# Unread products in TensorE's waits at the head and the tail of an adaptive-norm attention and expert kernel

## The chip, the cores and the metric

The kernel runs on one core of a Trainium2 chip. A time is device microseconds for one execution of the whole program; the time of a kernel is the median of its runs.

## What is computed

Eight batches (rows) of 512 tokens with 128 features. For each row, in the order of the reference (cut):

```python
h = layernorm(x) * (1 + ca) + sa
x = x + ga * attn(h)              # linear attention, 16 heads of 8, see below
h = layernorm(x) * (1 + cb) + sb
x = x + gb * ffn(h)

def attn(x):
    q, k, v = rope(silu(x @ Wq)), rope(silu(x @ Wk)), x @ Wv
    out = (tril(q @ k.T)) @ v     # no softmax
    out = out * sigmoid(x @ Wg1 @ Wg2)
    return layernorm(out) @ Wo

def ffn(x):
    x = x + softmax_attention(layernorm(x))      # 16 heads of 8
    return x + expert(layernorm(x))              # one of 8 experts by argmax, 128 -> 512 -> 128, gelu
```

## The kernel before

It is written engine by engine; the engines meet at semaphores. Rows go through a software pipeline: while row i is in its softmax attention (64 max products, 64 shifted score products with their exponentials, and the weighted values), the branch that prepares row i + 1 (`branch`) and the linear attention of row i + 2 (`inputs`) are woven in, and the finish of row i - 1 too. An order written out by hand in slots (the names in capitals, `T_X_AT`, `QKV_AT`, `T_H_AT` and so on) says at which slot each piece is issued; `Stage.go_on(slot)` runs a stage's generator up to that slot. Each engine runs the same slots.

On TensorE the program starts with the modulation matmuls (L948 to L954), then `inputs(0)` alone, then `branch(0)` with `inputs(1)`, then row 0's softmax with `branch(1)`, `outputs(0)` and `inputs(2)`, a loop over the middle rows, and the last rows written out; the last is `finish(B - 1)` alone. In the first two of these calls there is little or no softmax work beside the stages: row 0's max products start at slot 67 of the second call. Behind the last finish come the experts: 40 tiles of 128 tokens, gathered by expert.

The pieces that matter, by line: L961 is one of four 128x128 f32 transposes (`transpose_tiles`), used for the normed x, the queries and keys, the gated attention, the normed attention, the normed h, y, and the second norm. L1020 is the q/k/v projection of 128 tokens (t = 0 to 3), whose result ScalarE takes (L816 to L818) and VectorE turns to SiLU (L1377). L1027 is the gate. L977 is a unit of the linear attention (four matmuls of a K = 64 half), masked by VectorE (L1345); GpSimd spreads the queries into `q_blocks` (L663) for it. L994 to L1003 are an attend. L1053 is the out projection, L1065 the key and query projection of the softmax attention, L1137 a max product, reduced by VectorE (L1518). In the finish, L1083 transposes y back, L1108 is the projection, L1118 the router's logits, L1124 and L1125 count the tokens of each expert. L1227 transposes the first expert tile.

`aux[:, 1, :]` is 512 bf16 columns of zeros, set by GpSimd at the start; VectorE writes `ident_b` (L1529) and `aux[:, 0, :]` (L1531) after its first variances. Bank 2 of PSUM is written by the shifted scores (from slot 97 of the second call) and by the experts' first matmul, and by nothing else.

Of the kernel before, what the change touches and what calls it, by code (L numbers as in the profile page):

```python
# [75 lines left out]
def is_row(row, n):  # L76

    return isinstance(row, int) and row == n
# [69 lines left out]
def build(nc, a, out, scratch, slots):  # L148
    B, S, D = a["x"].shape
# [7 lines left out]
    with ExitStack() as ctx:  # L157
        def sb(name, shape, dt=F32):
            return ctx.enter_context(nc.sbuf_tensor(name, shape, dt))

        def sem(name):
            return ctx.enter_context(nc.semaphore(name))
# [4 lines left out]
        def const(name):  # L167
            s, n = TABLE[name]
            return table[:, s:s + n]
# [15 lines left out]
        ident_b = sb("ident_b", [P, P], BF16)  # L185
# [49 lines left out]
        aux = sb("aux", [P, 2, S], BF16)  # L235
# [51 lines left out]
        bank = ctx.enter_context(nc.psum_tensor("bank", [P, 8, S], F32))  # L287
# [5 lines left out]
        prepared = sem("prepared")  # L293
# [53 lines left out]
        aux_ready = sem("aux_ready")  # L347
# [597 lines left out]
        def _(pe):  # L945
            mm = nc.tensor.matmul
# [9 lines left out]
            def tile(T, t):  # L956
                return T[:, t * P:(t + 1) * P]

            def transpose_tiles(b, src, signal):
                for t in range(NT):  # L960
                    last = nc.tensor.transpose(tile(bank[:, b, :], t), src(t), ident)  # L961
                last.then_inc(signal, 1)
# [18 lines left out]
            def attend(row, c, core):  # L981

                if c >= 1 or not is_row(row, 0):
                    pe.wait_ge(gated, row * NT + c)
                if c == 0 and core is not None:
                    pe.wait_ge(y_ready, core * HG + 2)
                if c == 1:
                    pe.wait_ge(state_masked, row * (NT - 1) + 1)
                elif c >= 2:
                    pe.wait_ge(state_ready, row * (NT - 2) + c - 1)  # L990

                pe.wait_ge(unit_taken, row * UNITS + 2 * (c + 1))
                if c >= 1:
                    mm(bank[:, 5, 0:P], state[:, c - 1, :], tile(qT, c), start=True, stop=False,  # L994
                       skip_group_check=True)
                for n in range(4):
                    for q in range(HG):
                        last = mm(bank[QR * q:QR * (q + 1), 5, 0:P], v_heads[:, c, q, QR * n:QR * (n + 1)],  # L998
                                  scores_m[:, c % 2, q, n, :],
                                  start=c == 0 and n == 0, stop=n == 3, skip_group_check=True)  # L1000
                if c < NT - 1:

                    last = mm(bank[:, 5, P:2 * P], rot[:, c, P:2 * P], v[:, c, :], start=True, stop=True)  # L1003
                last.then_inc(attn_mm, 1)

            def inputs(row, core):

                b = 6
                yield T_X_AT
                pe.wait_ge(norm_ready, row * LNS + LN_X + 1)  # L1010
                if not is_row(row, 0):
                    pe.wait_ge(rest_ready, row * 2)
                transpose_tiles(b, lambda t: norm[:, t, :], transposed)
                for t in range(NT):
                    yield QKV_AT[t]
                    if t == 0:
                        pe.wait_ge(hT_ready, row * 3 + 1)
                    if t >= 2:
                        pe.wait_ge(silu_ready, row * NT + t - 1)
                    mm(bank[:, b + t % 2, 0:3 * P], tile(pT, t), attn_w[:, 0:3 * P], start=True, stop=True)\  # L1020
                        .then_inc(qkv_mm, 1)
                yield GATE_AT
                if is_row(row, 0):
                    pe.wait_ge(prepared, PREPARED)
                    pe.wait_ge(zeroed, 4)
                pe.wait_ge(silu_ready, row * NT + NT - 1)
                mm(bank[:, b, :], attn_w[:, 3 * P:4 * P], pT[:, :], start=True, stop=True).then_inc(gate_mm, 1)  # L1027
                yield T_QK_AT
                pe.wait_ge(rot_ready, row + 1)
                pe.wait_ge(gate_ready, row + 1)  # L1030
                transpose_tiles(b, lambda t: rot[:, t, 0:P], q_transposed)
                yield T_QK_AT + 1
                transpose_tiles(b + 1, lambda t: rot[:, t, P:2 * P], k_transposed)

                for at, c, n in sorted([(UNITS_AT[2 * c + n], c, n) for c in range(NT) for n in range(2)] +
                                       [(ATTENDS_AT[c], c, 2) for c in range(NT)]):
                    yield at
                    if n == 2:
                        attend(row, c, core)
                    else:  # L1040
                        if c == n == 0:
                            pe.wait_ge(kT_ready, row + 1)
                        unit(row, c, n)
                yield LN_ATTN_AT - 1
                pe.wait_ge(gated, row * NT + NT)
                transpose_tiles(6, lambda t: tile(attnT, t), attn_transposed)
                yield T_ATTN_AT
                pe.wait_ge(norm_ready, row * LNS + LN_ATTN + 1)
                transpose_tiles(7, lambda t: norm[:, t, :], transposed)
                yield OUT_AT  # L1050
                pe.wait_ge(hT_ready, row * 3 + 2)
                for t in range(NT):
                    last = mm(tile(bank[:, 6, :], t), tile(pT, t), attn_wo[:, :], start=True, stop=True)  # L1053
                last.then_inc(out_mm, 1)

            def branch(row):
                yield T_H_AT
                pe.wait_ge(norm_ready, row * LNS + LN_H + 1)
                transpose_tiles(7, lambda t: norm[:, t, :], transposed)

                for part in range(2):
                    yield KEY_AT[part]
                    if part == 0:
                        pe.wait_ge(hT_ready, row * 3 + 3)
                    mm(bank[:, 6 + part, :], msa_w[:, (1 - part) * P:(2 - part) * P], hT[:, :], start=True, stop=True)\  # L1065
                        .then_inc(qkproj_mm, 1)
# [12 lines left out]
            def transpose_y(row, g, b):  # L1079

                pe.wait_ge(yT_ready, row * HG + g + 1)
                for t in range(NT):
                    last = nc.tensor.transpose(tile(bank[:, b, :], t), tile(yT[:, g], t), ident)  # L1083
                last.then_inc(y_transposed, 1)
# [13 lines left out]
            def finish(row, has_next):  # L1098

                yield HEAD  # L1100
                transpose_y(row, HG - 1, 4)
                yield P_AT
                pe.wait_ge(y_ready, row * HG + HG)
                transpose_tiles(4, lambda t: y[:, t, :], p_transposed)
                yield PROJ_AT
                pe.wait_ge(pT_ready, row * 2 + 1)
                for t in range(NT):
                    last = mm(tile(bank[:, 4, :], t), tile(yzT, t), proj_w[:, :], start=True, stop=True)  # L1108
                last.then_inc(proj_mm, 1)
                yield T2_AT  # L1110
                pe.wait_ge(norm2_ready, row + 1)
                if has_next:
                    pe.wait_ge(shiftT_ready, row * HG + HG + 2)
                transpose_tiles(5, lambda t: rows[:, t, Z], p_transposed)
                yield LOGITS_AT
                pe.wait_ge(pT_ready, row * 2 + 2)
                for t in range(NT):
                    last = mm(bank[:, 5, t * E:(t + 1) * E], tile(yzT, t), router_w[:, :], start=True, stop=True)  # L1118
                last.then_inc(logits_mm, 1)

                yield COUNT_AT
                pe.wait_ge(routed, row + 1)
                flat = onehot[:, :, :].rearrange("p t e -> p (t e)")
                mm(bank[:, 5, P:P + NT * E], const("causal"), flat, start=True, stop=True)  # L1124
                mm(bank[:, 5, 2 * P:2 * P + NT * E], const("ones"), flat, start=True, stop=True).then_inc(counted, 1)  # L1125
# [117 lines left out]
            def down(n, r, is_first):  # L1243
# [7 lines left out]
                              start=t == 0, stop=t == HT - 1)  # L1251
                last.then_inc(down_mm, 1)

            pe.wait_ge(experts_ready, 2)
            pe.wait_ge(w_loaded, 32)
            transpose_z(0, 0)
# [387 lines left out]
```

## Time and profile before

| | us |
|---|---|
| median of 3 runs | 968.75 (968.21 to 969.64) |
| the profiled execution | 969.27 |
| its span, first to last instruction | 967.4 |
| mean granted TensorE clock of the span | 0.934 |
| busy: TensorE, VectorE, ScalarE, GpSimd | 772.1, 643.3, 507.6, 297.2 |

Times inside the profile count from the span's start. The granted clock is the share of 2.4 GHz that TensorE was given; it has two levels, 0.50 (1.2 GHz) and 1.00, and a stretch's figure is the mean of them. The busy time of TensorE has modelled ends. Idle time of an engine that is not on the chain which ends last costs nothing.

### The profile page before, as it was taken

To read this page: it belongs to the slowest core of one execution; us is meant where nothing else is said; L and a number is where in the kernel's file an instruction comes from. 1 tells how busy PE (TensorE), PEld (TensorE's weight loads), DVE (VectorE), ACT (ScalarE), POOL (GpSimd) and SP (SyncE) were. 2 spreads that over 40 slices of the span, in tenths; PEclk is the share of its full clock that TensorE was granted. 3 is DMA by queue.
4 is the path that set the end of the run, shared out by engine and by line. 5 is a ranking of instruction groups with operands and counts; after the bars stand their busy time and mean duration, and the time that the engine had idled before them with its cause. 6 is when DMAs were issued, how large, how long until landed. Compare 5 with 4: busy or idle time off the path is not lost.

```text
span 967.4 us, 16938 instructions
## 1 busy us (share of the span) xinstructions
PE 772.1 (80%) x4951; PEld 358.8 (37%) x5027; DVE 643.3 (66%) x1580; ACT 507.6 (52%) x1026; POOL 297.2 (31%) x317
## 2 busy tenths in 40 slices
PE   4635778897899789978997899799976889718996
PEld 1322342333333333433243333333332233217996
DVE  2433797488867986798679768967795487043453
ACT  2114028635763576357636763676365656615663
POOL 2523403402360236024503350335032002033564
PEclk9766799999899989999999999999999999958998
DMA  3204101301240125013300420042004201184441
GB/s 106 90 12 137 46 12 59 103 24 34 78 136 16 33 96 126 4 33 108 117 13 20 141 85 22 11 150 76 22 2 164 55 23 61 24 261 112 124 130 52
DMA packets 64906, 70.58 MB, mean 73 GB/s; under 512 B 8627, under 2 KB 56392, under 8 KB 64864
## 3 DMA queue, kind: packets, MB, share of 16 engines
q1 hardware_dynamic: 60960, 60.85, 21.6%
q0 software_dynamic: 3328, 8.41, 2.4%
q10 hardware_dynamic: 576, 0.79, 0.3%
q8 instruction: 22, 0.36, 0.2%
q14 instruction: 20, 0.16, 0.1%
HBM read 35.96 MB, written 23.84 MB: 62 GB/s over the span
## 4 chain that ended last, share of the span: by engine, by line
issue 33%; PE 28%; POOL 15%; DVE 11%; ACT 9%; another core or an unknown queue 1%; DMA 1%; POOLq 1%; SPq 1%; ACTq 0%; DVEq 0%
PE bank L1183 6%; PE bank L1137 5%; DVE negmax L1518 4%; PE bank L1167 4%; PE bank L977 4%; POOL out L774 4%; POOL rstd L646 3%; ACT exps L898 3%; POOL q_blocks L663 3%; PE bank L1020 2%; ACT norm L798 2%; PE bank L961 2%; PE bank L998 2%; DVE scores_m L1345 1%; DVE stats L1320 1%
## 5 line engine op out<-in xcount | busy, mean ns | idle before, releaser
L898 ACT ACTIVATE exps<-bank 128x512 f32<-128x512 f32 x512 | 292.4, 596 | 243.1 <-PE bank L1167 178.3
L1518 DVE TENSOR_REDUCE negmax<-bank 128x1 f32<-128x512 f32 x512 | 333.9, 683 | 94.9 <-PE bank L1137 85.6
L1137 PE MATMUL bank<-k_packed,q_pairs 128*128 128x512 bf16 x503 | 198.6, 399 | 52.5 <-DVE negmax L1518 45.9
L1167 PE MATMUL bank<-q_pairs,k_packed 128*128 128x512 bf16 x446 | 174.1, 392 | 28.7 <-ACT exps L898 18.3
L646 POOL TENSOR_TENSOR rstd<-vareps,minus_half 128x4 f32<-128x4 f32 x40 | 40.8, 1019 | 439.3 <-DVE vareps L1334 439.3
L1183 PE MATMUL bank<-exps,vones 128*32 128x512 f32 x1024 | 139.9, 617 | 5.8 <-ACT yT L903 5.3
L1137 PEld LDWEIGHTS bank<-k_packed,q_pairs 128*128 128x128 bf16 x512 | 49.5, 97 | 226.1 <-DVE negmax L1518 156.1
L1167 PEld LDWEIGHTS bank<-q_pairs,k_packed 128*128 128x128 bf16 x512 | 50.4, 101 | 131.7 <-ACT exps L898 85.0
L1345 DVE TENSOR_TENSOR scores_m<-bank,table 128x1024 f32<-128x1024 f32 x64 | 78.2, 1224 | 31.3 <-PE bank L977 30.8
L977 PE MATMUL bank<-q_blocks,kT 64*128 64x512 f32 x256 | 75.2, 671 | 7.0 <-DVE scores_m L1345 4.9
L663 POOL TENSOR_TENSOR q_blocks<-qT,table 128x1024 f32<-128x1024 f32 x32 | 59.7, 1896 | 20.8 <-ACT qT L825 20.8
L774 POOL DMA_INDIRECT out<-x,q_blocks x40 | 41.5, 1038 | 20.8 <-POOL pauses L639 18.5
L1249 PE MATMUL bank<-exps,yT 128*128 x320 | 43.9, 280 | 1.1 <-ACT yT L931 1.0
L1239 PE MATMUL bank<-vones,silu_qk 128*128 128x128 f32 x320 | 44.7, 285 | 0.0
L1429 DVE RECIPROCAL recip<-bank 128x16 f32<-128x16 f32 x32 | 8.0, 251 | 53.0 <-PE bank L1083 53.0
L961 PE MATMUL bank<-table,norm 128*128 128x128 f32 x96 | 17.9, 318 | 31.3 <-ACT norm L798 25.6
L1239 PEld LDWEIGHTS bank<-vones,silu_qk 128*128 128x128 f32 x320 | 40.5, 199 | 0.8 <-issue 0.4
L699 POOL TENSOR_TENSOR tanh_qk<-silu_qk,table 128x512 f32<-128x512 f32 x16 | 24.6, 1557 | 52.7 <-DVE silu_qk L1377 52.7
L798 ACT ACTIVATE norm<-x,offset,rstd 128x128 f32<-128x128 f32 x64 | 26.3, 482 | 26.0 <-POOL offset L649 26.0
L1249 PEld LDWEIGHTS bank<-exps,yT 128*128 128x128 f32 x320 | 39.0, 192 | 2.3 <-issue 2.1
L1586 DVE COPY silu_qk<-exps 128x512 f32 x40 | 17.1, 428 | 33.3 <-PE bank L1239 29.8
L889 ACT ACTIVATE shiftT<-bank 8x512 bf16<-8x512 f32 x32 | 18.4, 575 | 38.8 <-PE bank L1156 38.7
(165 smaller groups left out, 1038.5 us busy)
## 6 DMA issues: line engine op xcount, KB each, us to landing
k_packed<-packed_rows SPq DMA_DIRECT2D x32, 256.0 KB, 2.8
q_pairs<-packed_rows SPq DMA_DIRECT2D x128, 64.0 KB, 2.5
q_blocks<-slots SPq DMA_DIRECT2D x40, 192.5 KB, 2.4
packed_rows<-parts SPq DMA_DIRECT2D x24, 256.0 KB
packed_rows<-parts SPq DMA_DIRECT2D x8, 384.0 KB
packed_rows<-parts SPq DMA_DIRECT2D x24, 128.0 KB
x<-in_x SPq DMA_DIRECT2D x8, 256.0 KB, 2.9
rows<-modulation SPq DMA_DIRECT2D x8, 256.0 KB, 8.4
```

Of the source, the lines that this page charges most:

```text
L646: nc.gpsimd.tensor_tensor(rstd[:, k], vareps[:, k], minus_half[:, :], ALU.pow).then_inc(root_ready, 1)
L663: nc.gpsimd.tensor_tensor(q_blocks[:, c], qT[:, c * P:(c + 1) * P].unsqueeze(1) .broadcast_to([P, HEADS // 2, P]), const("half_mask").unsq ...
L774: pool.indirect_dma_start(out_rows, bass.IndirectOffsetOnAxis(ap=z_in[:, r, TOKEN].bitcast(U32), axis=0), y_tile[:, r % 4, :], None, bound ...
L898: nc.scalar.activation(exps[:, w % EXP_RING, j, :], bank[:, 2 + m % 2, :], ACT.Exp, scale=SCALE).then_inc(exp_ready, 1)
L977: last = mm(bank[:, b + half, :].rearrange("p (h n) -> p h n", n=P), tile(kT[on, :], c), q_blocks[on, c, HJ * n:HJ * (n + 1), :], start=Tr ...
L1137: mm(bank[:, a % 2, :], tile(q_pairs[:, g, j], t), k_part(g, j), start=True, stop=True)\
L1167: mm(bank[:, 2 + m % 2, :], tile(k_part(g, j), t), q_pairs[:, g, j], start=True, stop=True).then_inc(s2_mm, 1)
L1183: last = mm(bank[QR * j:QR * (j + 1), 4, on], vones[:, t, HJ * g + j, :], exps[:, w % EXP_RING, j, on], start=t == part == 0, stop=t == NT ...
L1239: last = mm(tile(bank[:, 2 + r % 2, :], t), tile(w1_tile[:, r % 2], t), zT[:, r % 2, :], start=True, stop=True)
L1249: last = mm(bank[:, 6 + r % 2, 0:P], tile(geluT[:, r % 2], t), w2[:, bass.ds(e, 1), t, :].rearrange("p a n -> p (a n)"), start=t == 0, sto ...
L1345: V.tensor_tensor(scores_m[:, c % 2].rearrange("p (a b) j n -> p b a j n", b=2)[:, n], bank[:, b:b + 2, :].rearrange("p a (j n) -> p a j n ...
L1518: V.tensor_reduce(negmax[:, g, j, t:t + 1], bank[:, a % 2, :], AX, ALU.max, negate=True)\
```

## The change

A helper issues n products of a bf16 identity with 512 columns of zeros into bank 2. They carry no semaphore and nobody reads them. They are put ahead of TensorE's waits: in `inputs(0)` and `inputs(1)`, `branch(0)`, the finish of the last row, and ahead of the experts. In all 233 products. The first use also waits for `ident_b` and `aux`. `alone` is true for rows 0 and 1 outside the loop.

```diff
+            def keep_busy(n):
+                for _ in range(n):
+                    mm(bank[:, 2, :], ident_b[:, :], aux[:, 1, :], start=True, stop=True)
             def inputs(row, core):
                 b = 6
+                alone = is_row(row, 0) or is_row(row, 1)
                 yield T_X_AT
+                if is_row(row, 0):
+                    pe.wait_ge(prepared, 1)
+                    pe.wait_ge(aux_ready, 2)
+                    keep_busy(8)
+                elif alone:
+                    keep_busy(8)
                 pe.wait_ge(norm_ready, row * LNS + LN_X + 1)
...
                 for t in range(NT):
                     yield QKV_AT[t]
+                    if alone and t != 1:
+                        keep_busy(3)
...
                 yield T_QK_AT
+                if alone:
+                    keep_busy(20)
                 pe.wait_ge(rot_ready, row + 1)
...
+                        if is_row(row, 0):
+                            keep_busy(8 if c == n == 0 else 0)
                         if c == n == 0:
                             pe.wait_ge(kT_ready, row + 1)
...
                 yield T_ATTN_AT
+                if is_row(row, 0):
+                    keep_busy(17)
                 pe.wait_ge(norm_ready, row * LNS + LN_ATTN + 1)
                 transpose_tiles(7, lambda t: norm[:, t, :], transposed)
                 yield OUT_AT
+                if is_row(row, 0):
+                    keep_busy(4)
                 pe.wait_ge(hT_ready, row * 3 + 2)
...
             def branch(row):
                 yield T_H_AT
+                if is_row(row, 0):
+                    keep_busy(50)
                 pe.wait_ge(norm_ready, row * LNS + LN_H + 1)
...
                     if part == 0:
+                        if is_row(row, 0):
+                            keep_busy(4)
                         pe.wait_ge(hT_ready, row * 3 + 3)
...
                 yield P_AT
+                if is_row(row, B - 1):
+                    keep_busy(5)
                 pe.wait_ge(y_ready, row * HG + HG)
...
                 yield PROJ_AT
+                if is_row(row, B - 1):
+                    keep_busy(4)
                 pe.wait_ge(pT_ready, row * 2 + 1)
...
                 yield T2_AT
+                if is_row(row, B - 1):
+                    keep_busy(20)
                 pe.wait_ge(norm2_ready, row + 1)
...
                 yield COUNT_AT
+                if is_row(row, B - 1):
+                    keep_busy(7)
                 pe.wait_ge(routed, row + 1)
...
+            keep_busy(40)
             pe.wait_ge(experts_ready, 2)
             pe.wait_ge(w_loaded, 32)
             transpose_z(0, 0)
```

## Rows read from the trace of the kernel before

**Rows 1.** Windows: length, busy us (x count) by engine, granted clock, DMA.
```profile
0.00:130.00 130.00, 72.46 (x443) 34.10 (x449) 58.62 (x148) 24.07 (x60) 41.55 (x39) 0.79 0.24 73
...
130.00:840.00 710.00, 608.05 (x3778) 239.06 (x3846) 533.97 (x1266) 427.64 (x870) 198.97 (x189) 0.97 0.21 62
...
57.40:59.60 2.20, 0.00 (x0) 0.00 (x0) 0.00 (x0) 1.50 (x4) 0.48 (x2) 0.50 0.00 0
```

**Rows 2.** Timeline of TensorE, 0 to 130 us: start, us, line, [idle before, releaser].
```profile
17.39 1.12 PE L961 MATMUL bank<-table,norm 128*128 128x128 f32 x4 [6.86 <-ACT norm L798]
19.45 5.11 PE L1020 MATMUL bank<-attn_w,pT 128*128 128x384 f32 x8 [0.95 <-ACT pT L792]
...
31.48 1.97 PE L961 MATMUL bank<-table,rot 128*128 128x128 f32 x8 [5.31 <-POOL rot L655]
35.41 6.23 PE L977 MATMUL bank<-q_blocks,kT 64*128 64x512 f32 x16 [1.96 <-POOL q_blocks L663]
...
49.67 1.13 PE L977 MATMUL bank<-q_blocks,kT 64*128 64x512 f32 x4
...
59.61 1.11 PE L961 MATMUL bank<-table,norm 128*128 128x128 f32 x4 [4.85 <-ACT norm L798]
61.59 2.08 PE L1053 MATMUL bank<-attn_wo,pT 128*128 128x128 f32 x8 [0.87 <-ACT pT L792]
77.56 1.12 PE L961 MATMUL bank<-table,norm 128*128 128x128 f32 x4 [13.89 <-ACT norm L798]
79.55 3.78 PE L1065 MATMUL bank<-hT,msa_w 128*128 128x512 f32 x4 [0.87 <-ACT hT L792]
85.13 1.09 PE L961 MATMUL bank<-table,norm 128*128 128x128 f32 x4 [1.81 <-DVE rest L1421]
...
99.22 1.12 PE L961 MATMUL bank<-table,rot 128*128 128x128 f32 x4 [5.17 <-POOL rot L655]
...
101.40 1.06 PE L1137 MATMUL bank<-k_packed,q_pairs 128*128 128x512 bf16 x2
...
103.96 2.08 PE L977 MATMUL bank<-q_blocks,kT 64*128 64x512 f32 x4
```

**Rows 3.** Timeline of TensorE, 844 to 875 us.
```profile
844.45 0.66 PE L961 MATMUL bank<-table,y 128*128 128x128 f32 x4 [0.68 <-DVE y L1431]
845.80 1.16 PE L1108 MATMUL bank<-proj_w,yzT 128*128 128x128 f32 x8 [0.69 <-ACT yzT L868]
852.69 1.12 PE L961 MATMUL bank<-table,rows 128*128 128x128 f32 x4 [5.73 <-ACT rows L798]
854.67 1.88 PE L1118 MATMUL bank<-router_w,yzT 128*128 128x8 f32 x8 [0.87 <-ACT yzT L874]
857.96 0.63 PE L1124 MATMUL bank<-onehot,table 128*128 128x32 f32 x2 [1.41 <-DVE onehot L1474]
...
874.76 0.45 PE L1227 MATMUL bank<-table,q_blocks 128*128 128x128 f32 x1 [15.74 <-DMA q_blocks<-slots]
```

**Rows 4.** Timeline of TensorE, 799 to 804 us, at full level.
```profile
799.85 0.95 PE L1118 MATMUL bank<-router_w,yzT 128*128 128x8 f32 x8
...
803.04 0.39 PE L1137 MATMUL bank<-k_packed,q_pairs 128*128 128x512 bf16 x1
803.27 0.38 PE L1167 MATMUL bank<-q_pairs,k_packed 128*128 128x512 bf16 x1
```

**Rows 5.** Timeline, all engines, at 14 us.
```profile
14.31 0.43 DVE L1531 CAST aux<-table 128x512 bf16<-128x512 f32 x1
```

**Rows 6.** Timeline of TensorE at 24 us: one projection, alone.
```profile
23.65 0.91 PE L1020 MATMUL bank<-attn_w,pT 128*128 128x384 f32 x2
```

**Rows 7.** Timeline of VectorE at 109 us.
```profile
109.10 1.22 DVE L1345 TENSOR_TENSOR scores_m<-bank,table 128x1024 f32<-128x1024 f32 x1 [0.60 <-PE bank L977]
```

**Rows 8.** Timeline of GpSimd at 101 us: two of four block products.
```profile
101.04 3.75 POOL L663 TENSOR_TENSOR q_blocks<-qT,table 128x1024 f32<-128x1024 f32 x2 [1.88 <-ACT qT L825]
```

**Rows 9.** DMA issues, 840 to 880 us: count, KB, us to landing.
```profile
exps<-in_w SPq DMA_DIRECT2D x1, 0.5 KB, 16.1
```

## The prediction

> **What bounds the kernel now.** I read the windows over three parts of the span first. The middle part (130 to 840 us) is the pipelined loop: VectorE has work in 534 of 710 us, TensorE in 608, and the granted clock is already 0.97 of full. The head (0 to 130 us) is another thing: the column says 0.79, and TensorE is busy in only 72 us [rows 1]. The chain of waits through the head is a single dependent line for two batches (norm, transpose, projection, SiLU, rotation, attention, norm), in which TensorE, ScalarE, VectorE and GpSimd take turns. So a shorter TensorE step in the head is worth its whole length, and the loop behind it only starts earlier. The tail (840 to 875 us) is such a line again.
>
> Then TensorE's timeline, for level and idle. Four transposes take 1.12 us at 59.61, where the column says 0.50 (1.2 GHz) for the stretch before [rows 1, 2], and 0.66 us at 844.45, at full level (2.4 GHz) [rows 3]. The four at 17.39 take 1.12 as well: the chip is at the lower level there too, whatever the column says ahead of its first recorded change. The idle gaps in brackets say how long each wait lasted and who ended it: 5.31, 4.85, 13.89 and 5.73 us are the long ones [rows 2, 3]. These are the places where the clock falls, and where the products go.
>
> **The price of a product.** Same shape and type as the max-score product of L1137. At full level two starts in a row lie 0.23 us apart (803.04, 803.27) [rows 4]; I take 0.216, since at half level two take 1.06 us, which is a lone one's 0.63 or so and a start-to-start of 0.43 [rows 2]. The modelled end of a matmul lies about 0.2 us after the moment at which the engine takes the next one, so a product train may fill the idle time plus 0.2 us. Filling is free up to there; beyond it, the train delays the real work, since TensorE takes its matmuls in order. Trains at full / half level: 3: 0.65 / 1.3, 4: 0.86 / 1.7, 8: 1.7 / 3.4, 17: 3.7 / 7.3, 20: 4.3 / 8.6, 50: 10.8 / 21.5.
>
> **Step 1, start to the end of row 0's projections.** The first train has a wait of its own, for `aux`, ready at 14.74 [rows 5] when only the transposes of 17.39 are queued behind it: it never ends last. TensorE is at half level, so 8 products last until 18.2, and the transposes start there and not at 17.39: +0.8. TensorE is then busy from 14.8 on instead of 17.39, so the level rises sooner than before, I take it about at the first projection. Two of its matmuls then take 0.91 and not 1.65 us [rows 2, 6]. But the trains of 3 cost: ahead of t = 2 the train (0.65) just fits beside the SiLU of t = 0; ahead of t = 3 TensorE has no idle time to give at full level, so it is late by about 0.65. Walking it through with the old ScalarE and VectorE durations, the last SiLU comes 5.8 us after the first projection against 6.3 before, and that projection itself starts at 20.2 instead of 19.45. Net +0.3. Bounds: -0.5 (full level by the transposes) to +2.1 (half level until shortly before 23.65 as now; each train of 3 is then 1.3 us).
>
> **Step 2, rotation wait.** 20 products (4.3) in 5.31 + 0.2: free. The query transposes save 1.12 - 0.66 = 0.46.
>
> **Step 3, row 0's units.** 8 products (1.7) fit beside ScalarE's copy and the first block product (1.96 idle [rows 2], and 0.4 more from faster transposes). The level then holds, and a unit (four L977) takes 1.13 and not about 2.08 us [rows 2]. The start is then set by VectorE's masking of 1.22 us a unit [rows 7]: units 0 to 3 are masked 6.1 us after the first starts, and walking on to unit 7 with attends between gives 14.9 us from the first L977 to the last masked unit, against 16.7 now (35.41 to 50.80 [rows 2] and a mask). -1.8. Bounds -0.9 (half lost to VectorE) and -2.4.
>
> **Step 4, row 0's norm and out projection.** 17 products (3.7) in 4.85 + 0.2 leave 1.4 idle; I take the level as held. Transposes -0.46. 4 products (0.86) in 0.87 + 0.2: free. L1053's eight take 2.08 at half, the same shape 1.16 at full [rows 2, 3]: -0.92.
>
> **Step 5, the long wait before row 0's branch.** 50 products last 10.8 of 13.89 + 0.2 us: some 3.2 us stay idle. In the kernel before the wait of 4.85 us began at 59.61 - 4.85 = 54.76, and the clock is 0.50 from 57.40 on at the latest [rows 1, 2]: it had fallen after at most 2.6 us without a matmul. So I take it that the level falls around here, either in the wait or in the burst behind it. Then the train of 4 at half (1.7 us against 1.07) is 0.6 late, and the rise inside the burst gives part of it back: +0.15. Bounds -1.3 (level never falls: 0.46 + 0.85) and +0.6.
>
> **Step 6, row 1's inputs.** 8 products in 1.81 + 0.2 fit at full. Transposes -0.46, projections as in step 1 but without its late start, -0.5. If the level is still low here, the train is 1.4 late instead.
>
> **Step 7, row 1's first units.** 20 products (4.3) in 5.17 + 0.2 are free. Now the first unit starts 4.74 us after the query transposes (99.22 to 103.96) [rows 2]. At full level TensorE could be through queries, keys and five max products after 3.0, the first block product sets 3.4 (a transpose burst, a copy, 1.9 us of GpSimd [rows 8]). The unit then ends at 4.5 and not 6.8; the second is masked from 7.0 and not from 9.9 (109.10 [rows 7]) since the max reductions take VectorE in between. From there VectorE is full. -2.8, which includes the transposes. Bounds -0.5 (the transposes alone; VectorE takes the rest) and -3.3.
>
> Head: 0.3 - 0.46 - 1.8 - 1.38 + 0.15 - 0.96 - 2.8 = -6.95.
>
> **Step 8, the tail.** 5 products (1.08) in 0.68 + 0.2: +0.2. 4 in 0.69 + 0.2: 0. 20 (4.3) in 5.73 + 0.2: free, 1.6 idle, level held. Transposes -0.46. L1118's eight: 1.88 at half [rows 3], 0.95 at full [rows 4]: -0.93. 7 products (1.5) in 1.41 + 0.2: free. The count matmuls (L1124 takes 0.63 at half [rows 3], L1125 comes behind it) get shorter by the transposes' ratio, about 0.45 for the two. Sum -1.65. It passes on: the weight load issued at 843.09 has landed 16.1 us later, at 859.2 [rows 9], before the pad stores can start even so.
>
> **Step 9, 40 products before the experts.** At full level 8.6 us of 15.74 [rows 3]; 7 us of idle follow, and the level falls as before. 0. Bounds: -0.5 (held) to +1.3 (all at half: 17.2 us against 15.9).
>
> Sum -8.6. The profiled execution took 969.27 (its span is 967.4), 0.5 over the median of 968.75. From its time: 960.7; as a median, **960.2 us**.
>
> The trace has four transposes at 1.12 us at half level and 0.66 us at full [rows 2, 3], so they are worth 0.46 us each time. The Trainium skill ("TensorE: Matmul & The Clock Gate", Part 4: PE-mode transpose) says that the full clock does not engage for transposes. By that rule the five transpose terms, about 2.3 us of the sum, would be nil, and the time 962.5; the trace does not agree with it on speed.
>
> **Rivals.**
> (a) The forecast: 0.57.
> (b) The level is held through the long wait too, or rises early at the start: steps 1 and 5 at their low ends, -8.6 - 0.8 - 1.45 = -10.9, 957.9. Against it: 3.2 us idle. 0.13.
> (c) VectorE eats the units: steps 3 and 7 at their high ends, +0.9 + 2.3, 963.4. For it: masks of 1.22 us and max reductions share VectorE there; against it: it waited for TensorE in this very stretch (0.60 us before 109.10 [rows 7]). 0.13.
> (d) Transposes gain nothing: 962.5, as above. 0.04.
> (e) The late rise: half level until 23 us (step 1 at +2.1) and in row 1 too (step 6 at +1.4 for -0.5): -4.9, 963.9. 0.06.
> (f) The other side: products of zeros do not lift or hold the level. Then each train costs its half price: beyond the idle time that is +3.1 at either rotation wait, +2.3 at the norm, +7.4 at the train of 50, +1.3 and +1.4 at the 8s, +2.7 at the 20 of the tail, some 10 more from the short trains: about +32, 1001. It decides once about a quarter of these overruns arises. Against it: nothing in the rows tells zeros from data; for it: nothing either. 0.04.
> (g) It does nothing: the level comes back without moving the end, since what is gained is waited for elsewhere (SyncE's loads of the packed rows land too late for an earlier first max product). The loads were not waited for in the head. 0.03.
>
> What this kernel's measurement can tell is about 0.2%, 1.9 us. Faster 0.93 (a to e), same 0.03, slower 0.04. The range takes (a) with its terms' bounds, and reaches to (b) and (e): 956.8 to 964.5. For (a) alone 958.5 to 962.
>
> **What would show it.** In the changed kernel's timeline: transposes at 31, 59, 85 and 99 us (less the shift) at 0.66; L1053's eight at 1.2; L977 with no 2.08; first transposes at about 18.2, not 17.4; the idle before the train-led work near 0 to 1.6, about 3.2 before the branch's transposes, and a half level right behind; L1118's eight at 0.95. The first unit of row 1 would start some 3.4 us after its query transposes. The prediction is wrong if the products come out at 0.43 us apart throughout, if the level falls inside waits with 1.4 us of idle, or if the loop behind takes longer than the 710 us of before.

## The result and the profile after

| | before | changed |
|---|---|---|
| median, us | 968.94 (968.21 to 969.64, 4 runs) | 961.68 (961.28 to 964.14, 4 runs) |
| the profiled execution, its span | 969.27, 967.4 | 961.29, 959.5 |
| mean granted clock of the span | 0.934 | 0.971 |
| TensorE busy | 772.1 | 819.3 |

The ratio is 0.9925 (95% interval 0.991 to 0.9941): 7.3 us faster, a gain of 0.75%. 58 of TensorE's busy us are the new products. VectorE, ScalarE and GpSimd are as busy as before.

The windows over the three parts of the span come first, as in [rows 1] (length, busy us and count of TensorE, weight loads, VectorE, ScalarE, GpSimd, granted clock, DMA share, GB/s); then four stretches in which TensorE waited or had just waited.

```profile
0.00:130.00 130.00, 100.30 (x622) 46.35 (x624) 65.10 (x167) 26.01 (x66) 42.78 (x41) 0.98 0.24 73
130.00:840.00 710.00, 620.21 (x3886) 241.53 (x3885) 530.09 (x1258) 427.24 (x868) 197.77 (x187) 0.98 0.21 64
71.30:74.41 3.11, 0.01 (x1) 0.00 (x1) 0.00 (x1) 1.65 (x4) 1.22 (x2) 1.00 0.74 231
74.70:78.00 3.30, 3.30 (x10) 1.78 (x9) 1.42 (x11) 0.78 (x1) 1.21 (x2) 0.50 0.02 5
843.00:846.00 3.00, 1.41 (x11) 1.18 (x11) 0.00 (x0) 1.44 (x3) 2.18 (x2) 1.00 1.06 294
846.10:849.40 3.30, 3.30 (x11) 1.56 (x10) 1.14 (x6) 0.00 (x0) 0.08 (x1) 0.50 0.96 272
```

The head went from 0.79 to 0.98. Both figures count the time ahead of the column's first recorded change (at 23 us before, at 20 us after) as full level, though the durations there are those of half level; over 24 to 130 us alone it is 0.74 before and 0.98 after. The two low stretches are worth a look: at 74.70 TensorE is busy the whole time and yet at half level. What lay just before it was 3.1 us without a matmul. At 846.10 it is the same, though in the 3 us before TensorE was idle for only a little more than half.

TensorE's timeline answers to [rows 2]. L962 is the product, L966 the transposes (L961 before), L1034 the projection (L1020), L982 a unit's matmul (L977), L1075 the out projection (L1053), L1091 the key projection (L1065).

```profile
14.92 3.57 PE L962 MATMUL bank<-aux,ident_b 128*128 128x512 bf16 x8 [4.40 <-DVE aux L1566]
18.29 1.06 PE L966 MATMUL bank<-table,norm 128*128 128x128 f32 x4
...
20.30 1.56 PE L1034 MATMUL bank<-attn_w,pT 128*128 128x384 f32 x4
...
31.68 1.09 PE L966 MATMUL bank<-table,rot 128*128 128x128 f32 x8 [1.45 <-POOL rot L655]
...
35.16 1.99 PE L982 MATMUL bank<-q_blocks,kT 64*128 64x512 f32 x8 [0.65 <-POOL q_blocks L663]
...
57.84 0.66 PE L966 MATMUL bank<-table,norm 128*128 128x128 f32 x4 [1.19 <-ACT norm L798]
...
59.36 1.16 PE L1075 MATMUL bank<-attn_wo,pT 128*128 128x128 f32 x8
60.35 10.96 PE L962 MATMUL bank<-aux,ident_b 128*128 128x512 bf16 x50
74.41 0.92 PE L966 MATMUL bank<-table,norm 128*128 128x128 f32 x4 [3.10 <-ACT norm L798]
75.13 1.91 PE L962 MATMUL bank<-aux,ident_b 128*128 128x512 bf16 x4
76.83 2.50 PE L1091 MATMUL bank<-hT,msa_w 128*128 128x512 f32 x4
...
94.85 0.65 PE L966 MATMUL bank<-table,rot 128*128 128x128 f32 x4 [1.50 <-POOL rot L655]
...
98.26 1.13 PE L982 MATMUL bank<-q_blocks,kT 64*128 64x512 f32 x4
```

The first train ends late and pushes the transposes from 17.39 to 18.29. From 20.3 to 74.7 everything is at full level: the four transposes at 57.84 take 0.66 for 1.11, the out projection 1.16 for 2.08, the first units 1.13 each for about 2.08. The train of 50 leaves 3.10 idle, the level falls, and the train of 4 behind takes 1.91 where the key projection could have begun. From 78 us on the level is full again. The first unit of row 1 starts 3.41 us after its query transposes, against 4.74.

The tail, which answers to [rows 3] (L1150 the logits, L1158 and L1159 the counts, L1261 the first expert tile):

```profile
834.46 1.24 PE L962 MATMUL bank<-aux,ident_b 128*128 128x512 bf16 x5
835.53 0.60 PE L966 MATMUL bank<-table,y 128*128 128x128 f32 x4
...
843.72 0.66 PE L966 MATMUL bank<-table,rows 128*128 128x128 f32 x4 [1.42 <-ACT rows L798]
845.24 1.15 PE L1150 MATMUL bank<-router_w,yzT 128*128 128x8 f32 x8 [0.87 <-ACT yzT L874]
846.25 3.15 PE L962 MATMUL bank<-aux,ident_b 128*128 128x512 bf16 x7
849.19 0.45 PE L1158 MATMUL bank<-onehot,table 128*128 128x32 f32 x2
849.48 0.39 PE L1159 MATMUL bank<-onehot,table 128*128 128x32 f32 x2
849.70 8.80 PE L962 MATMUL bank<-aux,ident_b 128*128 128x512 bf16 x40
866.33 0.44 PE L1261 MATMUL bank<-table,q_blocks 128*128 128x128 f32 x1 [7.83 <-DMA q_blocks<-slots]
```

The seven products ahead of the counts took 3.15 us, at half level, and the counts had no wait left before them: the train, not VectorE, ended last.

Now where the time came from. The table subtracts a start (or an end) in the trace of before from the same one in the trace of after; the step numbers are those of the prediction, and each entry is the change of that shift over the step.

| step, from and to | forecast | measured |
|---|---|---|
| 1, start to row 0's last SiLU (25.77, 25.97) | +0.3 | +0.20 |
| 2, to the first unit (35.41, 35.16) | -0.46 | -0.45 |
| 3, to the last masked unit (52.07, 50.29) | -1.8 | -1.52 |
| 4, to the branch's transposes (77.56, 74.41) | -1.38 | -1.37 |
| 5, to row 1's transposes (85.13, 81.99) | +0.15 | +0.01 |
| 6, to row 1's query transposes (99.22, 94.85) | -0.96 | -1.23 |
| 7, to row 1's last masked unit (127.65, 120.42) | -2.8 | -2.85 |
| the loop, to the last row's copy of yT (842.47, 833.31) | 0 | -1.94 |
| 8, to the last row's first slot store (861.57, 852.42) | -1.65 | 0.00 |
| 9, to the end (967.38, 959.46) | 0 | +1.24 |
| sum | -8.6 | -7.9 |

The head is as forecast. The loop gave what was not forecast, and the tail did not give what was. So the questions are: is the head's 7 us all there is; is it the level of the clock that brings it; and what happened in the loop and the tail.

### The profile page after: what moved, and what is told of

Read it like the earlier page. It is cut to its first block, busy times and chain, and to the rows that moved or that the text cites. A ratio compares the mean times of both kernels' runs of the same rounds, so it can differ in the third digit from the quotient of the medians.

```text
span 959.5 us, 17480 instructions
## 1 busy us (share of the span) xinstructions
PE 819.3 (85%) x5259; PEld 376.0 (39%) x5260; DVE 642.9 (67%) x1580; ACT 507.3 (53%) x1026; POOL 297.3 (31%) x317
## 4 chain that ended last, share of the span: by engine, by line
PE 36%; issue 25%; DVE 14%; POOL 13%; ACT 8%; DMA 1%; POOLq 1%; SPq 1%; ACTq 0%; DVEq 0%
PE bank L1217 8%; PE bank L1171 6%; PE bank L1201 5%; DVE negmax L1553 5%; PE bank L982 5%; POOL out L774 4%; ACT exps L898 3%; PE bank L1003 3%; POOL rstd L646 2%; PE bank L1034 2%; DVE stats L1355 2%; DVE scores_m L1380 2%; ACT norm L798 2%; PE bank L966 2%; POOL q_blocks L663 1%
## 5 line engine op out<-in xcount | busy, mean ns | idle before, releaser
L1201 PE MATMUL bank<-q_pairs,k_packed 128*128 128x512 bf16 x512 | 198.5, 392 | 25.9 <-ACT exps L898 19.3
L982 PE MATMUL bank<-q_blocks,kT 64*128 64x512 f32 x256 | 71.7, 639 | 6.5 <-DVE scores_m L1380 5.8
L962 PE MATMUL bank<-aux,ident_b 128*128 128x512 bf16 x233 | 58.0, 402 | 4.4 <-DVE aux L1566 4.4
L1217 PEld LDWEIGHTS bank<-exps,vones 128*32 128x32 f32 x1024 | 21.3, 109 | 43.0 <-issue 26.6
```

The lines of the kernel that those rows point to most:

```text
L982: last = mm(bank[:, b + half, :].rearrange("p (h n) -> p h n", n=P), tile(kT[on, :], c), q_blocks[on, c, HJ * n:HJ * (n + 1), :], start=Tr ...
L1201: mm(bank[:, 2 + m % 2, :], tile(k_part(g, j), t), q_pairs[:, g, j], start=True, stop=True).then_inc(s2_mm, 1)
L1217: last = mm(bank[QR * j:QR * (j + 1), 4, on], vones[:, t, HJ * g + j, :], exps[:, w % EXP_RING, j, on], start=t == part == 0, stop=t == NT ...
```

## The experiments

The kernels below were measured in three groups, each on one chip beside the kernel before; its medians were 967.38 in the first group (26 runs), 969.55 in the second (9) and 968.46 in the third (17). `head_only`, `tail_only`, `short_columns` and `no_threes` are the first group, `no_fifty`, `fill_fifty`, `no_forty` and `sized` the second. The times of a kernel spread over several us here, so ratios with intervals carry the verdicts, and the traces carry the places. The diffs are cut, and comments in them are not in the kernels. A count that is one or two short of the code (x62 for a train of 63) means records that the trace lacks.

### Head and tail apart

`head_only` drops the five trains of the finish and of the experts; `tail_only` keeps only those.

```diff
-                if is_row(row, B - 1):
-                    keep_busy(20)      # and 5, 4, 7 in the finish
...
-            keep_busy(40)
```

> Only the trains of the head (rows 0 and 1) stay; those of the last finish and ahead of the experts are gone. Theory A (all of the gain is made in the head, the tail's trains give and take the same): as the changed kernel, 961 to 962.5, the attended rows 7.2 us earlier at about 120 us. Theory B (the forecast: the tail is worth 1.65): 963 to 964. In the finish of the last row four transposes would take 1.1 and the eight logits matmuls 1.9 us again.

> Only the trains of the last finish and the 40 ahead of the experts. Theory A (tail worth nothing): 968 to 969.5. Theory B (forecast, worth 1.65): 967.3 or less. From the first transposes of the last finish to the first expert transpose it was 30.3 us before (844.45 to 874.76); A says 30 or more, B 29 or less.

`head_only`: 961.82, ratio 0.9933 (0.9908 to 0.9957). `tail_only`: 967.21, ratio 0.9995 (0.998 to 1.001). The head carries the gain, and the tail's trains as they stand are worth nothing that can be measured (the interval leaves room for 1.9 us at most). In their traces row 1's last masked unit ends 7.18 and 0.11 us earlier than before. `tail_only`'s finish, from its first transposes to the first expert tile, is 29.4 us (844.60 to 874.01) against 30.3: between the two theories; in this trace the level fell only at 855.8, behind the logits, and the counts start 12.98 us after the finish's first transposes, against 13.51 before. Little of it shows in the median.

### The same products, eight columns each

```diff
-                    mm(bank[:, 2, :], ident_b[:, :], aux[:, 1, :], start=True, stop=True)
+                    mm(bank[:, 2, 0:8], ident_b[:, :], aux[:, 1, 0:8], start=True, stop=True)
```

> The same 233 products in the same places, with 8 columns and not 512: a train is short and fills little of its wait. Theory A (the gain is the level of the clock, held by filled waits): the level falls in the long waits as in the kernel before, transposes at 1.1 us again, and the time is that of before, 968 to 970. Theory B (it is something else about having TensorE's queue issue, whatever its length): the gain stays, 961 to 963.

967.63, ratio 1.0003 (0.9985 to 1.0021). The trains are there, in the same places, and nothing is gained. Its window over the head, and the timeline at the query transposes:

```profile
0.00:130.00 130.00, 76.00 (x602) 41.01 (x607) 58.95 (x148) 24.15 (x60) 41.55 (x39) 0.79 0.24 73
```

```profile
25.83 0.65 PE L962 MATMUL bank<-aux,ident_b 128*128 128x8 bf16 x20
31.52 1.97 PE L966 MATMUL bank<-table,rot 128*128 128x128 f32 x8 [5.05 <-POOL rot L655]
33.29 0.40 PE L962 MATMUL bank<-aux,ident_b 128*128 128x8 bf16 x8
35.45 2.93 PE L982 MATMUL bank<-q_blocks,kT 64*128 64x512 f32 x6 [1.77 <-POOL q_blocks L663]
```

Twenty products last 0.65 us, 5.05 of the wait stay idle, and the eight transposes take 1.97 as before. So it is the filled wait, by way of the level, that brings the gain, and not that TensorE's queue has something to issue.

### The trains that are too long

`no_threes` drops the threes ahead of the projections and cuts the first train to 5.

```diff
                     pe.wait_ge(aux_ready, 2)
-                    keep_busy(8)
+                    keep_busy(5)
...
-                    if alone and t != 1:
-                        keep_busy(3)
```

> The trains of 3 ahead of the projections are gone and the first train has 5 and not 8 products. Theory A (trains longer than their wait delay the real work: 0.9 us at the first transposes, and ahead of the projections of t = 3): the first transposes start near 17.4, row 0's last SiLU ends some 1 us earlier than in the changed kernel, and row 1's by 0.6: 959.8 to 960.8. Theory B (the threes carry the level over the projections, and without them it comes later or falls): projections at 1.6 us, 962 or more.

```profile
14.87 2.29 PE L962 MATMUL bank<-aux,ident_b 128*128 128x512 bf16 x5 [4.34 <-DVE aux L1564]
17.37 1.09 PE L966 MATMUL bank<-table,norm 128*128 128x128 f32 x4 [0.21 <-ACT norm L798]
19.41 1.56 PE L1032 MATMUL bank<-attn_w,pT 128*128 128x384 f32 x4 [0.95 <-ACT pT L792]
21.66 1.56 PE L1032 MATMUL bank<-attn_w,pT 128*128 128x384 f32 x4 [0.70 <-DVE silu_qk L1410]
```

In this trace, theory A: the transposes start at 17.37, all the projections run at full level without the threes, row 0's last SiLU ends at 24.43 (25.97 in the changed kernel) and row 1's last masked unit is 9.41 us earlier than before, not 7.22. In the total, neither: 961.96, ratio 0.9943 (0.9925 to 0.9961), no faster than the changed kernel. Its trace lost 2.4 us of its lead in the loop (9.41 at row 1's last masked unit, 7.03 at the last copy of yT). Theory B is not out either: `sized` and `sized_again` below have the same first train of 5 and no threes in row 0, and there the level came only at 22.6 and 23.4 us. With 8 and the threes it came at 18.0 to 20.3 in all six traces.

### The long wait before the branch

`no_fifty` drops the 50 and the 4 behind; `fill_fifty` has 63 for 50.

```diff
                 if is_row(row, 0):
-                    keep_busy(50)
+                    keep_busy(63)
```

> The train of 50 and the train of 4 behind it are gone; the rest as in the changed kernel. Theory A (the 50 buy nothing, since the level falls in the 3.1 us left idle anyway): row 1's transposes start 7.57 us after the branch's, as with them, and row 1's first units come as early; median within 1 us of the changed kernel. Theory B (half the wait filled is half the gain): 1.5 us or more slower than the changed kernel.

> 63 products and not 50 in the branch's long wait: 13.6 us at full level in 13.89 + 0.2. Theory A (idle of 3.1 us is what lets the level fall): the branch's four transposes take 0.66 and not 0.92 us, the key projection starts 2.0 and not 2.4 us after them or earlier, row 1's transposes come about 1.2 us earlier by the trace, median 0.5 to 1.5 faster than the changed kernel. Theory B (the level falls for another reason, such as the train's zeros): as the changed kernel.

`no_fifty`: 962.01, 0.993 (0.9911 to 0.995). The branch's transposes take 1.12 again and row 1's come 8.02 us after them and not 7.57, since the train of 8 now runs partly at half level and ends late. From the branch's transposes to row 1's last masked unit it is 46.4 us, against 46.0 in the changed kernel, so the 50 and the 4 were worth 0.4 in the changed kernel's trace. That is nearer theory A, though not its unchanged 7.57.

`fill_fifty`: 960.49, 0.9905 (0.9878 to 0.9931). Its branch:

```profile
60.45 13.76 PE L962 MATMUL bank<-aux,ident_b 128*128 128x512 bf16 x62
74.50 0.65 PE L966 MATMUL bank<-table,norm 128*128 128x128 f32 x4 [0.29 <-ACT norm L798]
75.21 0.81 PE L962 MATMUL bank<-aux,ident_b 128*128 128x512 bf16 x3
76.03 1.98 PE L1091 MATMUL bank<-hT,msa_w 128*128 128x512 f32 x4
```

The level holds, the key projection starts 1.53 us after the transposes, and row 1's transposes follow at 80.77, 1.22 earlier than in the changed kernel. In the trace, theory A. The medians point the same way, but the interval overlaps that of the changed kernel (0.991 to 0.9941).

### The 40 before the experts

```diff
-            keep_busy(40)
```

> Only the 40 products ahead of the experts are gone. Theory A (they end 8 us before the first expert tile, the level falls behind them, they buy nothing): the same time as the changed kernel within 0.5 us, first expert tile and first store as far apart. Theory B (they warm the experts' start): 0.7 us or more slower, the first store later behind the first tile.

960.43, 0.992 (0.9901 to 0.9939): not slower than the changed kernel, theory A. First tile to first store is 8.45 us without them and 8.32 with them. But this trace holds a surprise. Its head is the changed kernel's, instruction for instruction, and yet the first transposes and the branch behind the 3.1 us of idle look like this:

```profile
18.21 0.60 PE L966 MATMUL bank<-table,norm 128*128 128x128 f32 x4
...
73.86 0.65 PE L966 MATMUL bank<-table,norm 128*128 128x128 f32 x4 [3.10 <-ACT norm L798]
74.36 1.03 PE L962 MATMUL bank<-aux,ident_b 128*128 128x512 bf16 x4
75.39 1.98 PE L1091 MATMUL bank<-hT,msa_w 128*128 128x512 f32 x4
```

The level came at 18.0 us and not at 20.0, which is worth 0.5 at row 0's last SiLU (25.43 for 25.97). Then the same 3.10 us without a matmul, and here the level held: from the branch's transposes to row 1's last masked unit it is 44.7 us, not 46.0. Row 1's last masked unit is 9.09 us earlier than before, not 7.22, by these two together.

### Sized trains, and both kernels again

`sized` takes what the runs above showed: no train longer than its wait at full level, and no wait with more than some tenths left.

```diff
-                    keep_busy(8)            # first train
+                    keep_busy(5)
...
-                    keep_busy(8)            # row 1's norm
+                    keep_busy(11)
...
-                    if alone and t != 1:
-                        keep_busy(3)
+                    if is_row(row, 1) and t == 0:
+                        keep_busy(4)
...
-                    keep_busy(20)           # rotation; likewise 22 for 17, 63 for 50
+                    keep_busy(24)
...
-                    keep_busy(5)            # the last finish
+                    keep_busy(3)
...
-                    keep_busy(20)
+                    keep_busy(26)
...
+                if is_row(row, B - 1):
+                    keep_busy(4)            # ahead of the logits' wait
                 pe.wait_ge(pT_ready, row * 2 + 2)
...
-            keep_busy(40)
```

> Every train sized to its wait at full level: the first has 5 products, the threes of row 0 are gone and row 1 has 4 ahead of its first projection, 24 for 20, 22 for 17, 63 for 50, 11 for 8 in row 1's norm wait; in the last finish 3 for 5, 26 for 20, 4 new ones ahead of the logits; none before the experts. Theory A (the head's loss is in overlong trains and the unfilled wait, the tail's in the level falling between the second norm and the counts): row 1's units 10 us or more earlier than in the kernel before (7.2 in the changed kernel), the last finish from its first transposes to its counts 12.0 us and not 13.5 or 13.7; 957 to 959.5 as a median, if the loop passes it on. Theory B (the loop behind takes back what the head gains beyond 7 us, since its own clock spells move): head as in A, median 961 to 963.

957.02 (956.21 to 957.56), ratio 0.9873 (0.9856 to 0.9889): 12.5 us below the kernel before on its chip. Row 1's last masked unit is 9.20 earlier, a little under the 10 of the expectation: the level in this execution came only at 22.6 us, row 0's projections ran at half level up to there, and row 0's last SiLU ends at 25.95 and not at the 24.43 of `no_threes`. In `sized_again` the level came at 23.4 us, and all eight took 5.14 us, as in the kernel before (5.11); the last SiLU ends at 25.51:

```profile
19.16 5.14 PE L1034 MATMUL bank<-attn_w,pT 128*128 128x384 f32 x8 [0.95 <-ACT pT L792]
```

So what the first train of 5 and the missing threes save where the level comes early, they lose where it comes late. Whether they are what made it late is not shown. The finish from its first transposes to its counts is 12.21 us (13.51 before, 13.66 in the changed kernel):

```profile
836.53 5.78 PE L962 MATMUL bank<-aux,ident_b 128*128 128x512 bf16 x26
842.42 0.66 PE L966 MATMUL bank<-table,rows 128*128 128x128 f32 x4
842.91 1.03 PE L962 MATMUL bank<-aux,ident_b 128*128 128x512 bf16 x3
843.94 1.06 PE L1152 MATMUL bank<-router_w,yzT 128*128 128x8 f32 x8
844.86 1.67 PE L962 MATMUL bank<-aux,ident_b 128*128 128x512 bf16 x7
846.40 0.41 PE L1160 MATMUL bank<-onehot,table 128*128 128x32 f32 x2
```

The third group is the changed kernel and this one again without an edit, and `sized_tail`, the kernel before with the sized trains of the finish alone.

> The changed kernel once more, beside the two below on one chip. Theory A (what the 3.1 us of idle do to the level changes from execution to execution, and the loop's own clock spells too): median 960 to 963, runs 3 us or more apart, the time falling as the mean clock of a run rises. Theory B (one cause, one time): runs within 1 us.

> The kernel with sized trains once more, unchanged. Theory A (its gain over the changed kernel is real): 3 us or more below the changed kernel on this chip. Theory B (luck of one chip and four runs): within 1.5 us of it.

> The kernel before with the sized trains of the last finish alone (3, 4, 26, 4, 7). Theory A (the tail is worth the forecast's 1.65 once no idle of 1.4 us is left between the second norm and the counts): from the last finish's first transposes to its first slot store 15.4 us, against 17.1 before and 16.9 in the changed kernel; 1.3 to 1.9 below the kernel before. Theory B (something else in the tail is the bound): within 0.7 of it.

| | median (runs) | ratio (interval) |
|---|---|---|
| after_again | 960.28 (957.82 to 964.51, 6) | 0.9927 (0.9907 to 0.9946) |
| sized_again | 957.98 (956.6 to 959.54, 5) | 0.99 (0.9887 to 0.9914) |
| sized_tail | 966.61 (964.65 to 968.27, 12) | 0.9983 (0.9971 to 0.9995) |

The changed kernel's own runs lie 6.7 us apart, theory A; the mean clock of the lowest is 0.975, of the highest 0.966, but the order is not strict (958.91 has 0.967). Its profiled execution held the level through the idle of 3.1 us:

```profile
70.80:73.90 3.10, 0.00 (x1) 0.00 (x0) 0.00 (x1) 1.65 (x4) 1.22 (x2) 1.00 0.77 229
73.90:78.00 4.10, 4.08 (x16) 1.94 (x17) 2.36 (x12) 2.18 (x5) 1.21 (x2) 1.00 0.02 6
```

`sized_again` is 2.3 us below it, between the two expectations (3 and 1.5), and the intervals of the two ratios overlap by a little. Against the kernel before it gains 10.5 us here and 12.5 in the second group. `sized` in the second group (0.9856 to 0.9889) lies clear of the changed kernel in the result (0.991 to 0.9941), on another chip. That sizing the trains is worth some 2 us or more is likely, and not settled. `sized_tail` needs 15.41 us from the finish's first transposes to the first slot store, against 17.12 before and 16.89 in the changed kernel, and its median is 1.85 lower (by the interval 0.5 to 2.8), theory A: the tail is worth what step 8 said, once its waits are filled.

### What the loop does with a lead

No run edits the loop, and yet it changes the lead. Lead over the profiled kernel before, at row 1's last masked unit and at the last copy of yT:

| | head's end | loop's end |
|---|---|---|
| changed kernel, and again | 7.22, 9.03 | 9.16, 11.44 |
| head_only, no_threes, fill_fifty | 7.18, 9.41, 8.46 | 6.20, 7.03, 7.14 |
| no_forty, no_fifty | 9.09, 6.58 | 10.96, 8.26 |
| sized, sized_again | 9.20, 9.63 | 10.26, 10.32 |
| tail_only, short_columns, sized_tail | 0.11, 0.19, 0.49 | 0.09, 0.59, 0.59 |

The 0.49 of `sized_tail`, whose head has no edit, is how far executions differ from their start alone. The loop moves the lead by -2.4 to +2.4 us. One place of it can be pointed at: `head_only` and the changed kernel have the same head and the same loop, and from 150 to 175 of the max reductions `head_only` loses 2.4 us of its lead. In that stretch its clock is at half for 10 us in a row, and the changed kernel's for some 3:

```profile
330.90:341.10 10.20, 9.72 (x35) 4.06 (x38) 7.90 (x21) 6.04 (x14) 3.58 (x4) 0.50 0.00 0
```

```profile
330.70:334.00 3.30, 3.24 (x13) 1.22 (x16) 3.27 (x12) 2.60 (x7) 1.42 (x2) 0.50 0.02 0
334.10:341.00 6.90, 6.36 (x41) 2.69 (x38) 6.13 (x18) 5.28 (x11) 2.06 (x3) 1.00 0.00 0
```

Three of the thirteen traces have such a low spell of 10.2 us at this place (`head_only`, `no_threes`, `fill_fifty`), and these three alone lose 2.2 to 2.4 us of their lead there. Of the kernels with trains in the head they are also the three whose lead shrinks over the whole loop. What decides between the two is not shown. The other change of the lead that stands out is in the wait for the shift rows ahead of the last row, which took 6.3 us before and 4.8 in the changed kernel. Over all thirteen traces it varies from 4.8 to 6.4 and does not follow the edits: `short_columns` has 4.9 and `no_threes` 6.2.

## Why the prediction was right, and where it was not

**The mechanism.** Right: short columns leave the clock at 0.79 in the head and the time at that of before, while full ones raise the clock to 0.98 and take 7.3 us off. Rival (f), that zeros do not hold the level, falls with the train of 50 in 10.96 us. Rival (c), that VectorE takes the units' gain, falls with step 7's 2.85. Rival (e), the late rise, did not come in the changed kernel (full level from 20.0 us), nor (g), that nothing reaches the end. Rival (d), that transposes gain nothing, falls with 0.66 for 1.11 in the four before row 0's out projection. The Trainium skill ("TensorE: Matmul & The Clock Gate", Part 4: PE-mode transpose) says that the full clock does not engage for transposes. On speed these rows do not agree: 0.66 us at granted 1.00, 1.11 at 0.50. Whether transposes count as work when the level is set, no run here shows.

**Steps 1 to 4, 6 and 7.** Each within 0.3 us of its term, as the table shows. The first train overran as worked out (18.29 against 18.2 forecast). Step 1 hits closer than it can be known: executions of unedited heads start up to 0.5 us apart, and an earlier rise of the level takes off 0.5 more.

**Step 5.** Its size was right (0.01 for 0.15), its ground only half. It took the level to fall behind 3.2 us of idle and gave 0.13 to rival (b), that it holds or rises early. Of five executions with the 50 that were profiled it fell in three (the changed kernel, `head_only`, `no_threes`) and held in two (`no_forty`, `after_again`), where from the branch's transposes to row 1's last masked unit 1.3 us less go by; with 63 it held in all three. In the same two executions the level also rose early (at 18.0 and 18.1 us), worth 0.5. So (b) was no rival to (a) but a state of the same kernel in some executions, worth 1.8 us where the prediction had 2.25.

**Step 8.** Wrong, and the largest miss of a step: 0.00 for -1.65. The step said that 1.6 us of idle would leave the level held. Here the 1.42 us before the second norm's transposes and the 0.87 before the logits came together, TensorE worked 1.4 of 3 us, and the level fell at 846, just as 7 products were queued ahead of the counts. At full level they fit (1.67 with `sized`); at half they took 3.15 and cost what the faster transposes and logits had given. This is no accident of one execution. In all seven traces with the trains of 5, 4, 20 and 7 the level falls between the second norm's transposes and the counts, and the counts start 13.0 to 14.3 us after the finish's first transposes (13.5 before). In the three with both waits filled it holds and they start at 12.2, and the step gives 1.7. Step 4 had much the same idle (1.19 us), but a train of 4 behind it filled the wait of 0.87, and there the level held in every trace; that the second idle was the missing piece fits this, but no run fills one of the two alone.

**Step 9.** The 40 do nothing, as said: 7.83 us of idle follow them. Most of the +1.24 measured over this part is in the DMA between the slot stores and the first tile (13.19 us before, 13.91 after) and in the stretch from first tile to first store (7.62 and 8.32), where the level rose 5.1 us behind the first tile before and 7.1 after. Neither needs the 40: `no_forty` has 13.70 and 8.45. Over the other runs they vary from 12.6 to 14.1 and from 7.4 to 8.4.

**The loop.** The prediction let the head's lead pass through unchanged. It gave +1.94 here and anything from -2.4 to +2.4 elsewhere. That 960.2 came so near to 961.68 is therefore in part luck: the head was right, the tail was forecast 1.65 too fast and the experts 1.24, and the loop's unforecast 1.94 made up for two thirds of that.

## What to carry to other kernels

Where a dependent line of several engines leaves TensorE in waits, products that nobody reads can hold its clock. Count what they may last at full level from the idle time of the trace, plus the tail of the modelled end. What goes beyond delays the real work (0.9 us at the first transposes here), and only where the level has yet to rise may an overlong train be worth its price. Judge a wait together with its neighbours: here idle stretches of 1.42 and 0.87 us with a short burst between them let the level fall, and the train behind the fall took 3.15 us for 1.67. Where the same idle lets the level fall in one execution and not in the next, one trace is one throw: look at several before you write down what a wait does.

## What the runs showed of the hardware

- The same instructions with the same 3.10 us idle were granted the full level in one execution and half in another, with 0.65 against 0.92 us for the transposes behind.
- The level can be half in a stretch that is busy throughout (74.70 to 78.00, 3.30 of 3.30 us), just behind 3.1 us without a matmul.
- The level stayed full through a train that moves nothing but zeros: 50 products in 10.96 us, 0.22 us each. With 8 columns each, 20 products took 0.65 us and did not keep it.
- Ahead of the first recorded change the page shows a clock of 1.00 where the durations are those of half level: 1.06 us for the transposes at 18.29 in the changed kernel, 1.12 at 17.39 before [rows 2].
